# Moving the input branch of a graph kernel behind its building loop, with shared loads and filler matmuls

### What is the reference?

```python
def reference(x, src, dst, edge_attr_64, W, W_msg, b_msg, W_ih, W_hh, b_ih, b_hh):
    h = x @ W.T                                       # layer 0
    x = layernorm(x + segment_mean(h[src], dst))
    h = x                                             # layer 1
    for t in range(2):
        msg_in = concat([h[dst], h[src], edge_attr_64], axis=1)
        a = msg_in @ W_msg[t] + b_msg[t]
        act = segment_mean(a, dst)                    # kept as it was where a node has no edge
        h = gru_cell(act, h, W_ih[t], W_hh[t], b_ih[t], b_hh[t])
    return layernorm(x + h)
```

### What was edited?

The building loop is taken out of the branch and runs for all inputs; only the rounds behind it are chosen by the flag. The loop begins when the first 125 of the 625 group codes are ready; the other windows and codes, and the parts of the check, are spread over the first steps (`checks`, `more_codes`). The loads of the GRU weights and biases go to SP's queue, and the other weights and `x` stay on ScalarE's. The product of the message and GRU weights takes three matmuls for each round in place of ten; GpSimd adds the rest. VectorE makes the edge keys ahead of the search. `keep_clock` issues twice eight matmuls whose result nobody reads. The matrix `big` is laid out step by step (not shown below), so that the staging area of the preparation stays free until step 6.

```diff
-        W_LOADS = 16 * (2 + 2 * 6)
+        GEN_LOADS = 16 * 9
+        EST = 5
+        W_LOADS, V_LOADS = 16 * 6, 16 * 8
...
+            for r in range(2):
+                sp.dma_start(wi_in[r], w_ih[r]).then_inc(v_in, 16)
+                sp.dma_start(wh_in[r][0:H, :], w_hh[r]).then_inc(v_in, 16)
+            for r in range(2):
+                for b_in, b in ((bi_in, b_ih), (bh_in, b_hh)):
+                    sp.dma_start(b_in[32 * r:32 * r + 3, :], b[r:r + 1, :].to_broadcast([3, 3 * H])).then_inc(v_in, 16)
             sp.wait_ge(key_ready, 1)
             sp.dma_start(key_dram.rearrange("(p c) -> p c", c=EC), key[0:P, :]).then_inc(key_out, 16)
...
-            def usual():
-                with sp.Fori(1, ITS) as it:
-                    load_windows(it, 0, SS_SP, True)
-                load_windows(ITS, 0, LS, True)
-
...
+            with sp.Fori(1, ITS) as it:
+                load_windows(it, 0, SS_SP, True)
+            load_windows(ITS, 0, LS, True)
             sp.wait_ge(flag_ready, 1)
             bad_inputs = sp.value_load(flag[0:1, 0:1], min_val=0, max_val=5)
-            with sp.If(bad_inputs == 0):
-                usual()
-            with sp.Else():
+            with sp.If(bad_inputs != 0):
...
             pool.wait_ge(key_out, 16)
             key_rows = key_dram.rearrange("(n o) -> n o", o=1)
             for j in range(5):
+                if j == 1:
+                    pool.wait_ge(xhigh_ready, 1)
+                    nc.gpsimd.tensor_tensor(xsq[0:P, :, :], X0[0:P, :, :], xparts[0:P, :, 0:H], ALU.subtract
+                                            ).then_inc(xrest_ready, 1)
                 pool.wait_ge(ptrs_ready, j + 2)
                 pool.indirect_dma_start(out=kwin[0:P, j, :], out_offset=None, in_=key_rows,
                                         in_offset=bass.IndirectOffsetOnAxis(ap=ptr_i[0:P, j:j + 1], axis=0)
-                                        ).then_inc(kwin_in, 16)
+                                        ).then_inc(kwin_in if j else kwin0_in, 16)
+            pool.wait_ge(estart_ready, 1)
+            load_windows(0, SS_SP, SS, False)
+            pool.wait_ge(ewin_in, 16)
+            pool.wait_ge(kwin0_in, 16)
+            pool.wait_ge(kwin_in, 4 * 16)
             bc = Chain(pool, bias_c)
             tt = nc.gpsimd.tensor_tensor
             bc.done(tt(part_of[0:BR, :], ident[0:BR, 0:3], ident[0:BR, 32:BR], ALU.add))
             pool.wait_ge(bias_ready, 2)
             bf = bias_f[0:BR, :]
+            pool.wait_ge(w_done, 3)
+            for r in range(2):
+                rows = slice(32 * r, 32 * r + 3)
+                own = w_he[r][0:H, 0:2 * H]
+                bc.done(tt(own, own, wh_in[r][0:H, 0:2 * H], ALU.add))
+                bc.done(tt(bias_f[rows, 0:3 * H], bias_f[rows, 0:3 * H], bi_in[rows, :], ALU.add))
+                bc.done(tt(bias_f[rows, 0:2 * H], bias_f[rows, 0:2 * H], bh_in[rows, 0:2 * H], ALU.add))
+                bc.done(pool.tensor_copy(bias_f[rows, 3 * H:4 * H], bh_in[rows, 2 * H:3 * H]))
             for k in range(3):
                 bc.done(pool.tensor_copy(bpart[k][0:BR, :], bf))
                 if k < 2:
@@ -411,21 +479,10 @@
             pool.tensor_copy(bias3[0:BR, :], bsel[0:BR, :]).then_inc(bias_done, 1)
...
+            with pool.Fori(1, ITS) as it:
+                load_windows(it, SS_SP, SS, True)
...
+            pool.wait_ge(flag_ready, 1)
+            bad_inputs = pool.value_load(flag[0:1, 0:1], min_val=0, max_val=5)
+            with pool.If(bad_inputs == 0):
+                usual()
...
             ch.done(v.tensor_copy(dst_f[0:P, :], dst_i[0:P, :]))
+            ch.done(v.tensor_scalar(q5[0:P, :], dst_f[0:P, 0:EC], 0.2, -0.4, ALU.mult, ALU.add))
...
+            v.scalar_tensor_tensor(key[0:P, :], tmp_f[0:P, :], 128.0, src_f[0:P, :], ALU.mult, ALU.add).then_inc(key_ready, 1)
+
             dve.wait_ge(rows_set, 4)
             ch.add(v.tensor_scalar(dst_h[0:P, 0:EC], dst_f[0:P, 0:EC], -MID, None, ALU.add))
             ch.done(v.tensor_tensor(first[0:P, :], dst_f[0:P, 0:1], first_adj[0:P, :], ALU.add))
@@ -496,68 +560,80 @@
             v.scalar_tensor_tensor(pick[0:P, :], thr_row[0:P, :], dst_f[0:P, EC:EC + 1], past[0:P, :], ALU.is_le,
                                    ALU.mult).then_inc(pick_ready, 1)
...
+            dve.wait_ge(consts, 10)
             for n, j in enumerate(WINDOWS):
...
-
-
-            dve.wait_ge(est_t, 1)
...
+                if n == 1:
+                    dve.wait_ge(est_t, 1)
+                    v.tensor_copy(estart_i[0:1, :], bank(EST)[0:1, 300:300 + NS]).then_inc(estart_ready, 1)
+
+            def low_codes(groups, from_):
+
+                ch.done(v.tensor_copy(key_i[:, groups], from_))
+                ch.done(v.tensor_scalar(lo_i[:, groups], key_i[:, groups], 127, None, ALU.bitwise_and))
+                dve.sem_inc(codes_ready, 1)
+
+            def high_codes(groups):
+
+                ch.done(v.tensor_scalar(hi_i[:, groups], key_i[:, groups], 7, None, ALU.logical_shift_right))
+                ch.done(v.tensor_tensor(hi_c[:, groups], hi_i[:, groups], gbase[:, groups], ALU.subtract))
+                dve.sem_inc(codes_ready, 1)
...
             dve.wait_ge(win_t, 1)
...
+            low_codes(slice(0, P), bank(1, P))
+            high_codes(slice(0, P))
             dve.wait_ge(codes_twice, 2)
...
+            def checks(it, i):
+
+                if (it, i) == (0, 1):
+                    dve.wait_ge(ewin_in, 16)
+                    v.tensor_copy(ewin_f[0:P, :], ewin_i[0:P, :]).then_inc(ewin_ready, 1)
+                if (it, i) == (0, 2):
+                    dve.wait_ge(ewin_t, 1)
+                    ch.done(v.tensor_tensor(ecode, bank(7, SC * NS).rearrange("p (c s) -> p s c", c=SC),
+                                            sbase.unsqueeze(2).to_broadcast([128, NS, SC]), ALU.subtract))
+                if (it, i) == (1, 0):
+                    dve.wait_ge(win_t, 2)
+                    low_codes(slice(P, 4 * P), bank(7, 3 * P))
+                if (it, i) == (1, 1):
+                    low_codes(slice(4 * P, NG), bank(4)[:, 300:300 + P])
+                if (it, i) == (1, 3):
+                    high_codes(slice(P, NG))
+                if (it, i) == (2, 0):
+                    dve.wait_ge(codes_twice, 5)
+                if (it, i) == (3, 0):
+                    ch.done(v.tensor_scalar(ok_g, hi_c, 0.0, None, ALU.is_ge))
+                    ch.done(v.scalar_tensor_tensor(ok_g, hi_c, float(NB * GD), ok_g, ALU.is_lt, ALU.mult,
+                                                   accum_out=stats[:, 0:1]))
+                if (it, i) == (3, 3):
+                    ch.done(v.tensor_tensor(same[0:P, :], dst_f[0:P, 1:EC + 1], dst_f[0:P, 0:EC], ALU.subtract))
+                    ch.done(v.tensor_scalar(step1[0:P, :], same[0:P, :], 1.0, None, ALU.is_equal, ALU.add,
+                                            accum_out=stats[0:P, 2:3]))
+                if (it, i) == (4, 0):
+                    ch.done(v.tensor_scalar(step1[0:P, :], same[0:P, :], 0.0, None, ALU.is_equal, ALU.add,
+                                            accum_out=stats[0:P, 3:4]))
+                    ch.done(v.tensor_scalar(ok_e, ecode, 0.0, None, ALU.is_ge))
+                if (it, i) == (4, 3):
+                    ch.done(v.scalar_tensor_tensor(ok_e, ecode, float(SD), ok_e, ALU.is_lt, ALU.mult,
+                                                   accum_out=stats[:, 1:2]))
+                if (it, i) == (5, 0):
+                    dve.wait_ge(xsq_ready, 1)
+                    ch.done(v.tensor_scalar(stats[0:P, 4:5], xsum[0:P, :], XMAX2, None, ALU.is_le))
+                    dve.sem_inc(stats_ready, 1)
+                if (it, i) == (6, 0):
+                    dve.wait_ge(stats_sum, 1)
+                    ch.done(v.tensor_tensor(bad[0:1, :], bank(4, 512, 1)[:, 300:305], bad[0:1, :], ALU.not_equal))
+                    ch.done(v.tensor_reduce(bad1[0:1, :], bad[0:1, :], mybir.AxisListType.X, ALU.add))
+                    v.tensor_copy(flag[0:1, :], bad1[0:1, :]).then_inc(flag_ready, 1)

...
+                    checks(it, i)
                     one_hots(it, i, ng)
...
+            for it in range(ITS):
+                build_step(it, SG, SS)
+            build_step(ITS, LG, LS)
+
             def usual():
-                for it in range(ITS):
-                    build_step(it, SG, SS)
-                build_step(ITS, LG, LS)
                 dve.wait_ge(gcn_used, ITS)
...
-                act.dma_start(wi_in[r], w_ih[r]).then_inc(w_in, 16)
-                act.dma_start(wh_in[r][0:H, :], w_hh[r]).then_inc(w_in, 16)
                 act.dma_start(bm_in[r], b_msg[r].rearrange("(k o) -> k o", o=1)).then_inc(w_in, 16)
-                act.dma_start(bi_in[r][0:1, :], b_ih[r:r + 1, :]).then_inc(w_in, 16)
-                act.dma_start(bh_in[r][0:1, :], b_hh[r:r + 1, :]).then_inc(w_in, 16)
...
+            act.wait_ge(w0t_ready, 1)
```

(213 more changed lines are left out.)

142 lines of the change are left out of this document (40 added, 102 removed).

### What did one profiled run look like?

How to read it: one execution, slowest core, us unless ns; L and a number is a source line. 1 busy time by engine, 2 the same in 40 slices (tenths; PEclk the granted TensorE clock), 3 DMA queues, 4 the chain that set the end, 5 groups by cost and what they waited for, 6 DMA issues and landing times.

```text
span 361.6 us, 7751 instructions
## 1 busy us (share of the span) xinstructions
PE 302.8 (84%) x2809; PEld 234.4 (65%) x2809; DVE 219.0 (61%) x540; ACT 152.1 (42%) x344; POOL 56.1 (16%) x104
## 2 busy tenths in 40 slices
PE   0476059999999999999999869969999899999840
PEld 0243039889898899889899854546666646666630
DVE  3953793756876688667876089642444453444583
ACT  0213461655776566656675576422222221111421
POOL 6164355110011101110110031111111000000001
PEclk9999999999999999999999866998999999999995
DMA  4342013142435333442342000000000000000022
GB/s 106 84 138 72 0 32 109 39 147 60 139 97 147 97 111 92 144 133 74 116 120 74 2 1 1 2 0 0 2 0 2 1 0 2 0 0 2 0 47 49
DMA packets 24465, 20.24 MB, mean 56 GB/s; under 512 B 9420, under 2 KB 23520, under 8 KB 24428
## 3 DMA queue, kind: packets, MB, share of 16 engines
q1 hardware_dynamic: 18202, 14.68, 14.5%
q0 software_dynamic: 1776, 3.73, 3.5%
q10 hardware_dynamic: 4450, 1.33, 1.6%
HBM read 18.71 MB, written 1.01 MB: 55 GB/s over the span
## 4 chain that ended last, share of the span: by engine, by line
PE 70%; DVE 20%; ACT 4%; issue 4%; DMA 1%; PEldq 0%; POOL 0%; DVEq 0%; SPq 0%; ACTq 0%
PE PS L1079 18%; PE PS L1068 12%; PE PS L1137 11%; PE PS L1086 9%; PE PS L1186 5%; PE PS L1190 4%; PE PS L1201 2%; DVE rdeg L570 2%; PE PS L1101 2%; DVE work L634 2%; PE PS L1175 2%; DVE work L620 1%; DMA big<-in_dst 1%; ACT work L976 1%; PE PS L1093 1%
## 5 line engine op out<-in xcount | busy, mean ns | idle before, releaser
L570 DVE TENSOR_TENSOR rdeg<-work 128x1008 bf16<-128x1008 bf16 (+1 forms) x127 | 83.3, 704 | 43.3 <-PE PS L1068 42.1
L865 ACT ACTIVATE big<-PS 128x500 f16<-128x500 f32 (+2 forms) x163 | 84.8, 589 | 55.4 <-PE PS L1068 55.0
L1137 PE MATMUL PS<-big,work 125*128 125x500 f16 (+1 forms) x350 | 70.9, 357 | 0.0
L1079 PE MATMUL PS<-work 128*64 128x25 f32 x1000 | 66.7, 223 | 0.0
L1079 PEld LDWEIGHTS PS<-work 128*64 128x64 f32 x1000 | 64.1, 145 | 2.7 <-issue 0.4
L1137 PEld LDWEIGHTS PS<-big,work 125*128 125x128 f16 x350 | 32.5, 98 | 32.7 <-issue 1.9
L1068 PE MATMUL PS<-rdeg 128*128 128x125 bf16 x401 | 35.1, 230 | 7.8 <-DVE rdeg L570 7.5
L1086 PE MATMUL PS<-big,work 125*128 125x250 f16 (+1 forms) x325 | 40.1, 277 | 0.0
L694 DVE TENSOR_TENSOR work<-work,PS 125x256 f32<-125x256 f32 (+1 forms) x14 | 5.5, 392 | 52.1 <-ACT work L976 52.0
L1068 PEld LDWEIGHTS PS<-rdeg 128*128 128x128 bf16 x401 | 26.1, 103 | 15.7 <-DVE rdeg L570 8.1
L1086 PEld LDWEIGHTS PS<-big,work 125*128 125x128 f16 x325 | 31.3, 103 | 3.3
(11 more groups left out here) (187 smaller groups left out, 306.9 us busy)
## 6 DMA issues: line engine op xcount, KB each, us to landing
work<-in_edge_attr SPq DMA_DIRECT2D x101, 128.0 KB, 2.3
work<-in_edge_attr POOLq DMA_DIRECT2D x24, 128.0 KB, 2.9
X<-in_x ACTq DMA_DIRECT2D x1, 781.2 KB
out<-work SPq DMA_DIRECT2D x1, 500.0 KB
out<-work SPq DMA_DIRECT2D x1, 250.0 KB
big<-in_dst SPq DMA_DIRECT2D x1, 207.5 KB
big<-in_src SPq DMA_DIRECT2D x1, 207.5 KB
key_scratch<-big SPq DMA_DIRECT2D x1, 207.5 KB
```

Source lines behind the costliest of these rows:

```text
L570: v.tensor_tensor(two[:, 0:m, 0:KW].rearrange("p g (k t) -> p g k t", t=2), codes[:, bass.ds(it * SG + first, m), :].unsqueeze(2).to_broad ...
L865: act.activation(A3[:, :, bass.ds(it * STEP + 20 * u, n * GD)].rearrange("p s (g d) -> p s g d", g=n), bank(UBANK[u % 5], n * P).rearrange ...
L1079: ins = mm(PS[H:128, 5, s * SD:(s + 1) * SD], ering[:, s, c, :], one_e[:, s, c, :], start=(c == 0), stop=(c == SC - 1))
L1137: ins = mm(bank(S % 2, w), parts[S // NT][0:P, s, :], A3[0:P, s, TILE * t:TILE * t + w], start=(s == 0), stop=(s == NB - 1))
```

### What were the times without the change?

| what | value |
|---|---|
| time, median of 3 runs (range) | 363.47 us (362.49 to 363.54) |
| profiled execution, own time | 363.26 us |
| its span in the trace | 361.6 us |
| TensorE busy | 302.8 us (84%) |
| VectorE busy | 219.0 us (61%) |
| ScalarE busy | 152.1 us (42%) |
| GpSimd busy | 56.1 us (16%) |
| mean granted TensorE clock | 0.964 |

### What was expected?

It took a serial chain through all engines to bound the kernel ahead of the loop, and TensorE in it. Sum: 363.5 - 14 (start) - 6 (clock) + 3 + 1.5 + 1.4 (given back) = 349 us, range 341 to 356.

### Faster or slower?

The kernel needs nearly the same time, 0.47% less.

The changed kernel takes 361.38 us (median of 20 runs, 359.34 to 364.33) against 363.57 us before (20 runs, 361.69 to 364.92). The ratio is 0.9953, with a 95% interval of 0.9933 to 0.9972: faster by half a per cent, a change clear of the noise but far from the 4% that were forecast. The profiled execution took 360.75 us, its span is 359.1 us, and its mean granted clock 0.917.

The account below looks back on a forecast made before the run.

Parts of the forecast that it names:

- The start: Ahead of the loop: most of the serial chain goes, first one-hot near 29.5 us instead of 43.74, minus 14 us.
- The two rounds of weight products: Ahead of the loop: about 4 us each instead of 6.25, begun some 2 us earlier, done near 26.5 us.
- The fillers, the transposition and the codes behind them: Between weights and first one-hot: eight fillers, one transposition and a fifth of the codes take another 3 us.
- What is given back: Three losses: TensorE waiting for GpSimd's windows 3 us, key transpositions and checks in the loop 1.5, the branch 1.4.
- key transpositions and checks inside the loop: Inside the building loop: this added work costs about 1.5 us.
- The clock: First steps of the loop: fillers keep TensorE at work, so edge blocks mostly escape the lower level, minus 6 us.
- TensorE's wait for GpSimd: Steps 0 and 1: GpSimd's subtraction, gathers and longer bias chain delay edge windows; TensorE waits about 3 us.
- the way to a slower kernel: Loop: waits for GpSimd drop TensorE's clock, twelve more of 25 edge blocks run lower, 373 us; slower given 0.04.
- The branch: Behind the loop: the branch, 1.4 us from flag to first one-hot before, still stands on the path, plus 1.4 us.

### Why the forecast of 349 us was wrong

**The start: right in kind, and near in size partly by luck.** The forecast took 14 us off the path ahead of the first one-hot; 12.8 us went (43.74 to 30.98 us). Two errors in it nearly cancel. The two rounds of weight products were to be done at 26.5 us and were done at 23.98, as a round lasts 3.45 us and not 4. The fillers, the transposition and the codes behind them were to take 3 us and took 7.0: 2.68 us for the first eight fillers, 0.12 for the transposition and 4.2 for the codes. In the codes one operation of VectorE on 128x125 elements took 2.56 us where the next of its kind took 0.23:

```profile
27.20 2.56 DVE L580 TENSOR_SCALAR big<-big 128x125 int32<-128x125 int32 x1
29.90 0.23 DVE L585 TENSOR_SCALAR big<-big 128x125 int32<-128x125 int32 x1
```

```profile
26.66 3.02 POOL L446 TENSOR_TENSOR big<-X,work 125x1600 f32<-125x1600 f32 x1 [6.82 <-ACT work L937]
```

Above are the timelines of VectorE and of GpSimd in the changed kernel: VectorE's operation ended at 29.76 us, 0.08 us behind GpSimd's subtraction. With that subtraction moved later it took 0.22 us. The Trainium skill describes in "SBUF — State Buffer", section "Who interferes with whom", that the two engines share one pair of ports, and that where an instruction of VectorE in a two-port mode meets one of GpSimd, whoever issues first holds the pair for its whole instruction and the other blocks. The trace agrees here: VectorE's operation ended 0.08 us behind GpSimd's.

**What is given back: the step that failed, and the main cause.** The forecast put 1.5 us for key transpositions and checks inside the loop, as busy time. What they cost is not their busy time but waits by order: VectorE works through its instructions in order, and at the head of step 1 and of step 6 it stood at an instruction that needs a product which TensorE issues last in the step before. So it made none of the one-hots ahead that TensorE needs to go on. VectorE idled for 10.28 and 6.05 us. TensorE lost 4.6 us at the start of step 1 and 3.3 us around step 6; another 1.2 us went until step 2, of which 0.8 us are products behind the pause that still ran slower than in the kernel before. With only those two products issued earlier (the transpositions before the second edge block of step 0, the statistics in the middle of step 5) the kernel took 352.95 us instead of 361.38, the pause ahead of the first sweep of step 1 fell from 6.31 to 1.70 us, and in its trace the rounds began at 193.59 us instead of 203.41. So these two waits, 8.4 us by the medians, are the main cause of the small result: they took most of the 12.8 us which the start had gained.

**The clock: the second step that failed.** The forecast gave 6 us for it. The fillers did raise the clock, from 2.68 us for the first eight to 1.60 us for the next eight, at the upper of the two levels. Then TensorE waited 4.11 us for the first one-hots, worked on eight products, waited again, and at 33 us the granted clock fell to 0.50, the lower level; 40 edge products took 4.39 us, as before the change. The Trainium skill states in "TensorE: Matmul & The Clock Gate", section "Part 1: The HAM clock gate", that the lower rate is the default and that activity releases it; the two groups of fillers agree. With the fillers left out the kernel took 360.60 us, and with 28 in the second group in place of eight, until the first one-hots came, 360.52 us: no difference to 361.38 clear of the intervals, and 4.39 us for 40 edge products in both. What the forecast had wrong is that the level reached ahead of the loop would last: step 0 waits for VectorE again and again, and loses the clock by that. Only with fillers in those pauses too did 40 edge products of step 0 take 2.44 us, and there, in the execution profiled, the clock fell in the next step. What an upper level kept through both steps would be worth in time stays open: the four executions of that kernel, which also had the two products issued earlier, took 350.2 to 357.3 us, beside 352.95 without those fillers.

**TensorE's wait for GpSimd: it did not come.** The forecast had 3 us for edge windows fetched late. They were there in time: in step 0 the second edge block starts at 47.10 us, with no pause behind the products ahead of it, and so does that of step 1, at 68.49 us. With that the way to a slower kernel, at 373 us by edge blocks at the lower level, did not come either: from step 1 on a full block takes 2.44 us. The forecast also read the wrong row for the subtraction: the 5.78 us are those of the addition that undid it, and the subtraction itself took 3.46 us before and 3.02 us after. GpSimd's work cost time at another place, through VectorE, as above.

**The branch: right, at 1.0 us for 1.4.** Ahead of the first product of the rounds TensorE stands 1.40 us instead of 0.41, and the lead of the changed kernel shrinks by 1.0 us there.

The sum with the measured terms, to the first product of the rounds: -12.8 for the start, +0.9 within step 0, +4.6 at the start of step 1, +1.2 to step 2, +0.2 up to step 5, +3.3 at step 6 and +1.0 for the branch make -1.6 us, where the traces show -1.7. Another 0.8 us comes off in the rounds, whose code is the same; its cause stays open. Against the forecast the start gave 1.2 us less and the clock none of its 6, step 0 took 0.9 us more, and the waits by order, with the slower products behind them, took 7.8 us more than the 1.5 allowed; the wait for GpSimd that did not come (3 us), the branch and the rounds gave some of it back.

### What carries over to other kernels?

When serial preparation is spread into a pipelined loop, do not ask how long each piece is busy, but on what it waits and where that stands in the other engine's order: an engine that executes in order and has to be a few batches ahead loses all of its lead at one wait for a product that comes last in a step. Place the producer a good part of a step ahead of the consumer. Matmuls without use are wasted when the work behind them keeps stopping, as here with 8 or 28 of them right ahead of the loop; look first whether the work that follows can keep TensorE busy by itself.

### What did the runs show of the hardware?

- One GpSimd instruction can hold up an instruction of VectorE until it ends, and by the traces did so in both kernels, at places of which the forecast did not speak. In the kernel before, a single one-hot that began at 45.53 us took 3.50 us (otherwise some 0.6 to 0.7), while GpSimd's subtraction ran from 45.03 to 48.49 us; in the changed kernel it was the operation of 2.57 us ahead of the first one-hot, and in the run without fillers the first pair of one-hots, at 3.60 us. Moving the subtraction later freed the operation of 2.57 us (0.22 us), so there the cause is shown by a run.
- It is not always VectorE that loses. In the kernel before, GpSimd's addition of the same size began at 53.50 us, while VectorE made one-hots without a pause until 56.40 us; they took 0.67 to 0.80 us each, as elsewhere, and the addition took 5.78 us where the subtraction took 3.46. That is read from one trace alone.
- The granted clock can read 1.00 while TensorE runs at its lower level. In the kernel before, and in the run without fillers, it reads 1.00 over the whole of step 0, and 40 edge products take 4.40 and 4.39 us; in the changed kernel it reads 0.50 there, and they take 4.39. What tells the level is the duration of a product of known shape.
